# Two parts of a transformer kernel in one block instead of two, with a wait on the last addition to y at the seam

## What was changed

Each function now returns its five engine programs in place of opening a block, and `build` opens one block in which each engine runs the first and then the second. At the seam SyncE, GpSimd and VectorE wait for the third count of `y_added`, TensorE for `last_inverted`; ScalarE has its old wait for the variances. Eleven matmuls without use ahead of the seam become six, those behind it write to D[0] in place of C[0], and ScalarE's early square root, which loads its table, writes to a tile that lives through both parts.

```diff
+class Parts:
+    def __init__(self, sync, tensor, scalar, vector, gpsimd):
+        self.sync, self.tensor, self.scalar, self.vector, self.gpsimd = sync, tensor, scalar, vector, gpsimd
...
-        block = ctx.enter_context(nc.Block())
-
-        @block.sync
-        def _(sp):
+        def sync(sp):
...
             project_raw(HALVES - 1)
-            keep_warm(nc, m, pv, 11)
+            keep_warm(nc, m, pv, 6)
...
-            nc.scalar.activation(sum_cols[:, 0:1], m.eps[:, 0:1], ACT.Sqrt)
+            nc.scalar.activation(m.b_qk[:, 0, 0:1], m.eps[:, 0:1], ACT.Sqrt)
...
+        return Parts(sync, tensor, scalar, vector, gpsimd)
...
-        block = ctx.enter_context(nc.Block())
-
-        @block.sync
-        def _(sp):
+        def sync(sp):
+            sp.wait_ge(s["y_added"], 3)
             for e in range(EXPERTS):
...
-        @block.gpsimd
-        def _(pool):
+        def gpsimd(pool):
+            pool.wait_ge(s["y_added"], 3)
             nc.gpsimd.memset(row_n[:, :], float(TOKENS))
...
                 pe.wait_ge(s["ffn_loaded"], 16 * FFN_LOADS)
+                pe.wait_ge(s["last_inverted"], 2)
                 for c in range(3):
                     nc.tensor.transpose(D[1][:, c * P:(c + 1) * P], w.qkv_raw[:, c, :], m.ident[:, :])
-                keep_warm(nc, m, C[0], 7)
+                keep_warm(nc, m, D[0], 7)
...
+            dve.wait_ge(s["y_added"], 3)
             for p in R2:
                 y_stats(p)
...
-        attention(nc, m, s)
-        behind_attention(nc, m, s)
+        stages = [attention(nc, m, s), behind_attention(nc, m, s)]
+        block = ctx.enter_context(nc.Block())
+
+        @block.vector
+        def _(dve):
+            for stage in stages:
+                stage.vector(dve)
```

More of the change, by code:

```diff
@@ L282, in _, with tensor @@
                     invert(2 * st)
-        @block.tensor
-        def _(pe):
+        def tensor(pe):
             def take(name):
@@ L556, in _, with scalar @@
             project_raw(HALVES - 1)
-            keep_warm(nc, m, pv, 11)
-        @block.scalar
-        def _(act):
+            keep_warm(nc, m, pv, 6)
+        def scalar(act):
             def got(name):
@@ L719, in _, with vector @@
             last.then_inc(s["last_scaled"], 1)
-            nc.scalar.activation(sum_cols[:, 0:1], m.eps[:, 0:1], ACT.Sqrt)
-        @block.vector
-        def _(dve):
+            nc.scalar.activation(m.b_qk[:, 0, 0:1], m.eps[:, 0:1], ACT.Sqrt)
+        def vector(dve):
             def got(name):
@@ L1498, in _ @@
             prepare_weights()
-            keep_warm(nc, m, C[0], 9)
+            keep_warm(nc, m, D[0], 9)
             pe.wait_ge(s["post_scalar"], 1)
-            keep_warm(nc, m, C[0], 13)
+            keep_warm(nc, m, D[0], 13)
             pe.wait_ge(s["root"][0], 2)
-            keep_warm(nc, m, C[0], 5)
+            keep_warm(nc, m, D[0], 5)
             pe.wait_ge(s["root"][1], 2)
-            keep_warm(nc, m, C[0], 4)
+            keep_warm(nc, m, D[0], 4)
             turn_x(0)
-            keep_warm(nc, m, C[0], 2)
+            keep_warm(nc, m, D[0], 2)
             turn_x(1)
@@ L1953, in build, with _ @@
         ffn_weights(m, sb)
-        attention(nc, m, s)
-        behind_attention(nc, m, s)
+        stages = [attention(nc, m, s), behind_attention(nc, m, s)]
+        block = ctx.enter_context(nc.Block())
+        @block.sync
+        def _(sp):
+            for stage in stages:
+                stage.sync(sp)
+        @block.tensor
+        def _(pe):
+            for stage in stages:
+                stage.tensor(pe)
+        @block.scalar
+        def _(act):
+            for stage in stages:
+                stage.scalar(act)
+        @block.vector
+        def _(dve):
+            for stage in stages:
+                stage.vector(dve)
+        @block.gpsimd
+        def _(pool):
+            for stage in stages:
+                stage.gpsimd(pool)
 def kernel(**inputs):
```

## The computation

```python
x = x + _layernorm(_L0_attn_ref(_layernorm(x), W_qkv, b_qkv, W_out, b_out))      # 16 heads of 64, softmax
x = x + _layernorm(_L0_ffn_ref(_layernorm(x), enc_W, ..., ln_g, ln_b))           # 8 experts, top 2, hidden 128
x = x + _layernorm(_L1_attn_ref(_layernorm(x), w_qkv, b_qkv, w_o, b_o))          # 8 heads, no softmax
x = x + _layernorm(_L1_ffn_ref(_layernorm(x), Wr, W1, b1, W2, b2))               # 8 experts, top 2, hidden 512
return x
```

## The kernel as it stood

| what | us |
|---|---|
| time, median of 3 runs (lowest, highest) | 500.62 (500.46, 502.05) |
| the profiled execution's own time | 500.56 |
| its span, core 0, the slowest | 498.8 |
| spans of the eight cores | 493.4 (core 3) to 498.8 |
| TensorE busy on core 0 | 472.1 (95%) |
| core 0 at the seam: VectorE from the end of L845 to the first statistics of y | 2.43 |
| core 3 at the seam: the same wait of VectorE | 1.63 |
| mean granted TensorE clock, core 0 and core 3 | 0.985 and 0.994 |

### Its profile

How to read it: one execution, slowest core, us unless ns; L and a number is a source line. 1 busy time by engine, 2 the same in 40 slices (tenths; PEclk the granted TensorE clock), 3 DMA queues, 4 the chain that set the end, 5 groups by cost and what they waited for, 6 DMA issues and landing times. The chain is left out here.

```text
span 498.8 us, 7368 instructions; the slowest of 8 cores (493.4 to 498.8 us)
## 1 busy us (share of the span) xinstructions
PE 472.1 (95%) x2733; PEld 247.9 (50%) x2733; DVE 281.0 (56%) x520; ACT 265.0 (53%) x407; POOL 316.8 (64%) x183
## 2 busy tenths in 40 slices
PE   6799999999999999999999999999999999968995
PEld 2454454545454544445545444444553454525795
DVE  6565565655557565655645656655347445592533
ACT  3866556554654655555555555545335764442554
POOL 3548786878778988888897979798743735000000
PEclk9999999999999999999999999999898989998999
DMA  3200010201100010132101001000005700000000
GB/s 98 50 13 1 2 30 5 59 1 33 28 17 23 12 30 2 32 66 17 33 17 19 23 2 34 2 21 23 1 0 147 193 0 1 1 0 1 1 3 11
DMA packets 31576, 13.07 MB, mean 26 GB/s; under 512 B 17450, under 2 KB 28468, under 8 KB 31540
## 3 DMA queue, kind: packets, MB, share of 16 engines
q1 hardware_dynamic: 31540, 12.60, 10.9%
HBM read 12.34 MB, written 0.19 MB: 25 GB/s over the span
## 5 line engine op out<-in xcount | busy, mean ns | idle before, releaser
L993 POOL TENSOR_TENSOR key_sum<-key_sum,probs 128x1024 f32<-128x1024 f32 (+1 forms) x96 | 223.6, 2329 | 46.0 <-ACT probs L634 37.3
L778 DVE TENSOR_REDUCE maxima<-mx 128x2 f32<-128x1024 f32 x120 | 146.9, 1224 | 118.3 <-PE mx L337 118.2
L634 ACT ACTIVATE probs<-scores 128x1024 f32<-128x1024 f32 x128 | 124.4, 1023 | 77.7 <-PE scores L382 65.5
L403 PE MATMUL pv<-probs,v 128*64 128x512 f32 x512 | 125.3, 611 | 0.0
L337 PE MATMUL mx<-ka,q_hi 64*128 64x512 f32 x248 | 63.3, 506 | 1.7 <-ACT ka L590 1.2
L403 PEld LDWEIGHTS pv<-probs,v 128*64 128x64 f32 x512 | 31.4, 137 | 55.5 <-issue 50.6
L382 PE MATMUL scores<-q_hi,kd_hi 64*128 64x512 f32 x256 | 54.3, 419 | 0.0
L382 PE MATMUL scores<-q_hi,kd_lo 64*128 64x512 f32 x256 | 50.8, 391 | 0.0
L382 PE MATMUL scores<-q_lo,kd_hi 64*128 64x512 f32 x256 | 50.5, 389 | 0.0
L337 PEld LDWEIGHTS mx<-ka,q_hi 64*128 64x128 f32 x248 | 23.4, 184 | 44.6 <-issue 22.7
L993 POOL TENSOR_TENSOR key_sum<-probs 128x1024 f32<-128x1024 f32 (+1 forms) x16 | 36.8, 2301 | 9.9 <-ACT probs L634 9.8
(11 more groups left out here) (338 smaller groups left out, 649.4 us busy)
## 6 DMA issues: line engine op xcount, KB each, us to landing
inv_sum<-inv_sums SPq DMA_DIRECT2D x28, 128.0 KB, 3.1
w_raw<-in_L_ffn_W_dram SPq DMA_DIRECT2D x8, 256.0 KB, 5.3
w<-in_L_ffn_W_dram SPq DMA_DIRECT2D x8, 256.0 KB, 7.2
w_raw<-in_L_attn_W_qkv_dram SPq DMA_DIRECT2D x8, 128.0 KB, 2.2
sum_cols<-row_sum SPq DMA_DIRECT2D x56, 1.0 KB, 1.7
x<-in_L_attn_data_dram SPq DMA_DIRECT2D x4, 128.0 KB, 3.5
probs<-in_L_attn_W_qkv_dram SPq DMA_DIRECT2D x2, 256.0 KB, 5.1
w_out<-in_L_attn_W_out_dram SPq DMA_DIRECT2D x1, 512.0 KB
```

The source lines that it names most:

```text
L403: last = nc.tensor.matmul(pv[HALF[h], :], v[:, kt, cols], probs[:, u % RING, h, :], start=kt == 0, stop=kt == KEY_TILES - 1)
L634: nc.scalar.activation(probs[:, u % RING, :, :], scores[u % 2][:, :, :], ACT.Exp, scale=HD ** -0.5).then_inc(s["exp_done"], 1)
L778: nc.vector.tensor_reduce(maxima[:, i // 2, :, i % 2], mx[:, :, :], X, ALU.max).then_inc(s["mx_free"], 1)
L993: nc.gpsimd.tensor_tensor(key_sum[half % 2][:, heads, :], old, probs[:, u % RING, heads, :], ALU.add).then_inc(s["keys_added"], 1)
```

## Measured

The edit hardly moved the run time (-0.41%).

| | kernel before | changed kernel |
|---|---|---|
| time, median of 18 runs (us) | 501.69 | 499.88 |
| lowest | 499.77 | 498.08 |
| ratio to before (95% interval) | | 0.9959 (0.9946 to 0.9973) |
| span of the slowest core, profiled execution | 498.8 (core 0) | 497.1 (core 6) |
| VectorE's wait at the seam, mean of 8 cores | 1.82 | 0.04 |

The changed kernel is 0.41% faster by the ratio, about 2.1 us. Slow executions (539.68 and 560.02 us among the 18 of the kernel before) are left out of the ratios and mean spans throughout, and the ratio is not the quotient of the two medians above, which lie 1.8 us apart. The median of the three runs before the prediction was 500.62 us; over 18 runs the same kernel has 501.69 us.

A forecast was written before the change was run, and what follows sets the result against it. The prediction took VectorE's chain to set the end at the seam, held there by the meeting. It summed 500.6 - 2.3 (earlier statistics) + 0.1 (given back) = 498.4 us, range 496.7 to 500.6 us.

The forecast's parts named there:

- VectorE sets the end at the seam: At the seam: VectorE's last addition to y ends at 376.00 us, and the chain ending last begins with its statistics.
- the 2.3 us itself: At the seam, core 0: statistics begin at about 376.1 us instead of 378.42, moving everything behind up by 2.3 us.
- TensorE with its eleven matmuls holds the meeting: At the seam: TensorE's useless matmuls run until 378.13 us, and the meeting adds another 0.3 us.
- VectorE's wait for its own addition: At the seam after the change: VectorE waits only for its last addition to y, estimated at 0.1 us.
- 0.1 us is given back: Behind the seam: TensorE, perhaps 0.1 to 0.2 us late with wo's transpose, and ScalarE's slack; counted as 0.1 us lost.
- The way to end slower: Seam or encoder matmuls: fewer busy matmuls prolong or add low clock, giving 502.5 us; slower by over 0.3%, chance 0.08.

## Afterwards

### Why the prediction was right, and where its terms were off

The main cause: in the kernel before, a meeting of all engines stood between the last addition to y and the statistics of y, and VectorE, whose chain sets the end there, waited 1.32 to 2.43 us in it, 1.82 us as the mean of the eight cores. With the semaphore in place of the meeting the wait is 0.03 to 0.04 us on every core. In a kernel of one block where VectorE alone had to wait for eleven useless matmuls, the wait was 1.73 us and the time back at 0.9994 of the kernel before, while the changed kernel on the same chip had 0.9964; one block with eleven matmuls and without that wait, on another chip, had 0.9950. By the rows, six matmuls in place of eleven with the meeting kept shorten the wait by 0.80 us, one block with the eleven kept by 1.79 us; in one block the step from eleven to six is worth 0.24 us more, behind the seam.

- That VectorE sets the end at the seam, and its statistics begin 2.3 us earlier: right in kind. Behind the seam nothing was lost: from the statistics of y to the first addition to x it took 4.85 to 4.87 us before and 4.87 to 4.89 us after, by core.
- The term of the sum that was off is the 2.3 us itself. It was the wait of the slowest core of one execution, 2.43 us, less 0.1 us. Other cores of nearly the same span had waited 1.40 us (span 498.6 us) and 1.34 us (498.1 us), and which core is slowest changes with the execution. The mean of eight cores is the better size: 1.8 us. The mean of the cores' spans fell by 1.8 us when the changed kernel ran a second time beside the kernel before. The measured 0.41%, 2.1 us, has an interval of 1.4 to 2.7 us and can't choose between the two. That the forecast ratio, 0.9956 (498.4 to 500.6), lies so near the measured 0.9959 is therefore partly luck.
- That TensorE with its eleven matmuls holds the meeting: true of the kernel before, and half of the story. With six matmuls and the meeting kept, VectorE still waited 1.02 us, because ScalarE's early square root with its table load (1.28 us) ended 0.72 us behind VectorE, and the meeting adds 0.3 us. Moved behind the meeting it left 0.52 us. The prediction had not looked at who would come last once TensorE came early; since the change took the whole meeting away, this cost it nothing.
- That VectorE's wait for its own addition costs 0.1 us: it cost 0.03 to 0.04 us.
- That 0.1 us is given back, because TensorE no longer waits for the reordered wo and comes late to its transpose: it wasn't. On five of the eight cores TensorE still waited, 0.38 to 1.51 us. On the three where it had no wait left, the transpose started 0.29 to 0.31 us after the reordered wo began to be written, against 0.28 to 0.29 us before, so the slack was used up there but no more. With eleven matmuls in one block TensorE does come late, and 0.24 us were lost in the mean, 1.15 us on the worst core.
- The way to end slower, that fewer busy matmuls leave the clock low for longer: it didn't happen to the changed kernel, whose mean granted clock over all cores was 0.985, as that of the kernel before was on the same chip. The 502.5 us forecast for it was not added up from rows. Such a stretch can cost something: with six matmuls and the meeting kept, one core of eight had a clock of 0.50 from 374 to 380 us and lost 0.77 us behind the seam.
- The time of 498.4 us, against 499.88 us measured, is low mostly because it was counted from 500.62 us, the median of three runs, while 18 runs of the same kernel have 501.69 us.

The Trainium skill, page "TensorE: Matmul & The Clock Gate", section "What's actually happening", says that the clock has a low and a full level of 1.2 and 2.4 GHz, and that the moment at which it switches isn't tied to the kernel's start. The rows agree with the two levels and with a phase that differs by core: at the seam the granted clock was 0.50 for a stretch on most cores, while core 5 of the changed kernel had 1.00 throughout 372 to 378 us, and the same eleven matmuls took 3.14 us on one core and 4.24 us on another. That is why the wait in the meeting differed by core.

### What to carry to other kernels

A meeting of all engines costs the engine on the critical chain the lateness of the last to arrive, and 0.3 us here on top. List every engine's last instruction ahead of it, useless matmuls and table loads too, since removing the first late engine only uncovers the next. Size such a gain by the mean over the cores and not by the slowest core of one profile, and when engines are ordered by semaphores alone, work with no use ahead of the seam hurts only where its engine is wanted next.

### What the runs showed of the hardware

VectorE's first normalisation of y takes nearly twice its second, in the kernel before and in the changed one. GpSimd clears e1_lo (e_lo in the rows) at that moment. Timeline of the changed kernel, core 6:

```profile
379.41 1.11 DVE L1041 TENSOR_SCALAR post_half<-y,mv,rstd_half 128x128 f32<-128x128 f32 x2
379.42 0.96 POOL L1266 MEMSET e_lo<- 128x1024 f32 x1
...
380.84 0.60 DVE L1041 TENSOR_SCALAR post_half<-y,mv,rstd_half 128x128 f32<-128x128 f32 x2
```

In the kernel where only VectorE waited for eleven matmuls, GpSimd was ahead with its clearing of e1_lo, and the same two instructions took 0.60 us together (core 3):

```profile
381.71 0.96 POOL L1267 MEMSET e_lo<- 128x1024 f32 x1
...
383.39 0.60 DVE L1042 TENSOR_SCALAR post_half<-y,mv,rstd_half 128x128 f32<-128x128 f32 x2
```

A single one of these instructions took up to 1.04 us beside the clearing (core 6), and 0.34 us without it; the clearing took 0.96 us either way. Without the overlap the additions to x came 4.55 to 4.60 us behind the statistics on all cores, in place of 4.87 us, so an estimated 0.3 us of the chain go to that clearing, also after the change. The page "SBUF — State Buffer" of the Trainium skill, section "Who interferes with whom", says that VectorE's tensor_scalar and copy can need a pair of ports that GpSimd shares, and that the later of the two then stands still. The rows agree that one of the two is held; they start 0.01 us apart, so which came first the rows don't show. No run here moved the clearing alone.

ScalarE's table load took 1.28 us and began 0.01 us behind the instruction ahead of it (375.77 and 375.78 us on core 6 of the changed kernel); the square root behind it began 0.02 us after the load's end (377.06 and 377.08 us). The page "ScalarE: Activation LUTs", section "What ACT_TABLE_LOAD costs", of the Trainium skill gives 1283 ns for the load and 1380 ns more to drain; the first agrees, and the second doesn't show at this place.
